# Four layers in one launch: a new order of the attention's steps, and a change in who does what

**Trace summary.** One profiled execution on the slowest core, in us unless ns is written; L12 is line 12 of the kernel. 1 busy time (PEld: TensorE's weight loads), 2 busy tenths in 40 slices (PEclk: granted clock), 3 DMA queues, 4 the chain that ended last, 5 costly groups with the idle time before them and its releaser, 6 DMA issues.

```text
span 1627.2 us, 43914 instructions
## 1 busy us (share of the span) xinstructions
PE 1431.1 (88%) x14426; PEld 989.2 (61%) x14426; DVE 1182.8 (73%) x2740; ACT 1007.2 (62%) x2283; POOL 948.0 (58%) x1421
## 2 busy tenths in 40 slices
PE   2999999999999999999597888888887899999997
PEld 1666666666666666666364455544444688888885
DVE  2477777777777777777598798988999566666664
ACT  2577777777777777777264333333332677777774
POOL 0155555555555555555588788888888344444443
PEclk7699999999999999999799899999999899999999
DMA  7000000000000000000000000000000000000000
GB/s 228 6 7 6 6 6 6 5 6 5 6 5 6 5 6 5 6 5 5 1 1 0 1 1 1 0 0 0 0 0 1 1 7 13 13 13 13 13 13 20
DMA packets 31928, 18.02 MB, mean 11 GB/s; under 512 B 2705, under 2 KB 30481, under 8 KB 31889
## 3 DMA queue, kind: packets, MB, share of 16 engines
q1 hardware_dynamic: 29008, 14.18, 3.1%
q10 hardware_dynamic: 2880, 3.35, 0.6%
HBM read 13.33 MB, written 4.19 MB: 11 GB/s over the span
## 4 chain that ended last, share of the span: by engine, by line
PE 52%; POOL 16%; issue 13%; ACT 9%; POOLq 4%; DVE 4%; SPq 2%; ACTq 1%; DVEq 0%; DMA 0%
PE bank L631 20%; PE bank L414 9%; PE bank L443 8%; ACT probs L756 8%; POOL kv L1390 7%; POOL rs L1305 3%; PE bank L423 3%; POOLq L1354 3%; POOL X L1355 3%; PE bank L432 3%; PE bank L407 2%; PE bank L401 2%; PE bank L463 1%; POOL rs L1304 1%; SPq L354 1%
## 5 line engine op out<-in xcount | busy, mean ns | idle before, releaser
L1026 DVE TENSOR_REDUCE m<-bank 128x8 f32<-128x1024 f32 x256 | 312.2, 1220 | 85.3 <-PE bank L401 74.5
L756 ACT ACTIVATE probs<-bank 128x1024 f32<-128x1024 f32 x256 | 248.2, 1022 | 182.4 <-PE bank L432 182.4
L1334 POOL TENSOR_TENSOR kx<-kT,cst 128x512 fp32r<-128x512 f32 x128 | 132.9, 1038 | 176.5 <-ACT kT L735 174.6
L738 ACT ACTIVATE qx<-bank,bqs,cst 128x128 f32<-128x128 f32 x512 | 195.1, 487 | 0.0
L443 PE MATMUL bank<-probs,vz 128*32 128x128 f32 x4096 | 140.1, 278 | 54.3 <-ACT probs L756 50.2
L1427 POOL TENSOR_TENSOR hal<-gated,hah 128x512 fp32r<-128x512 f32 x64 | 82.1, 1294 | 179.3 <-ACT hah L917 179.3
L861 ACT ACTIVATE kvh<-kv 128x720 fp32r<-128x720 f32 x64 | 51.4, 804 | 217.9 <-POOL kv L1390 211.2
L443 PEld LDWEIGHTS bank<-probs,vz 128*32 128x32 f32 x4096 | 105.7, 110 | 94.4 <-ACT probs L756 86.2
L1390 POOL TENSOR_TENSOR kv<-va,phi 128x1152 f32<-128x1152 f32 x64 | 148.3, 2317 | 9.2 <-DVE phi L1165 9.2
L1305 POOL TENSOR_TENSOR rs<-rs,half 128x1 f32<-128x1 f32 (+1 forms) x224 | 141.7, 632 | 17.6
L414 PE MATMUL bank<-qx,kT 32*128 32x512 f32 x1024 | 149.4, 654 | 0.0
(11 more groups left out here) (192 smaller groups left out, 3836.5 us busy)
## 6 DMA issues: line engine op xcount, KB each, us to landing
xTw<-in_xT SPq DMA_DIRECT2D x64, 64.0 KB, 1.8
X<-in_x SPq DMA_DIRECT2D x8, 512.0 KB, 10.3
out_y<-X SPq DMA_DIRECT2D x16, 256.0 KB, 2.3
w<-in_h1T ACTq DMA_DIRECT2D x1, 1024.0 KB, 9.6
w<-in_h2T ACTq DMA_DIRECT2D x1, 1024.0 KB, 12.4
cst<-in_cst SPq DMA_DIRECT2D x1, 392.0 KB, 3.5
w<-in_w3T ACTq DMA_DIRECT2D x1, 256.0 KB, 5.5
w<-in_w1T ACTq DMA_DIRECT2D x1, 256.0 KB, 5.9
```

Of the source, the lines that this page charges most:

```text
L738: last = act.activation(qx[r][:, j, :], PJ[:, 0:P], ACT.Identity, bias=bqs[b][:, j:j + 1], scale=cst[:, C_MQ + j:C_MQ + j + 1])
L756: act.activation(probs[b][:, 2 * half:2 * half + 2].rearrange("p g j q -> p (g j q)"), S[:, half * 1024:(half + 1) * 1024], ACT.Exp).then_ ...
L1026: dve.tensor_reduce(m32[b][:, 2 * half:2 * half + 2, 0:J], M.rearrange("p (g j k) -> p g j k", j=J, k=P), AX.X, ALU.max, negate=True).then ...
L1334: pool.tensor_tensor(kx[r][:], kT[r][:].unsqueeze(1).to_broadcast([P, J, P]), cst[:, C_MK:C_MK + J].unsqueeze(2).to_broadcast([P, J, P]), ...
```

**Timings so far.**

| | before |
|---|---|
| median of 3 executions | 1626.57 us (1625.15 to 1631.0) |
| the profiled execution | 1629.01 us, span 1627.2 us |
| TensorE busy | 1431.1 us (88%) |
| VectorE busy | 1182.8 us (73%) |
| ACT busy | 1007.2 us (62%) |
| GpSimd busy | 948.0 us (58%) |
| from 400 to 760 us (attention): TensorE, VectorE, ACT, GpSimd | 333.05, 265.80, 276.24, 201.76 us of 360 |
| from 960 to 1230 us (linear attention): the same | 226.71, 244.50, 98.80, 239.18 us of 270 |
| units of the attention from 100 to 700 us | 207 reductions (L1026), two per unit: 5.8 us per unit |

**Task.**

```python
x = _layernorm(x + attention(x))         # windows of 128 rows, twice ("local", "global"), 16 heads of 8
x = _layernorm(x + gated_ffn(x))
x = _layernorm(x + linear_attention(x))  # cumulative sums over the rows, 16 heads
x = _layernorm(x + ternary_ffn(x))
...
# attention, for each of the two weight sets:
q, k, v = heads(x @ proj @ W_in.T + b_in)
scores = q @ k.T / sqrt(8) + mask        # mask adds 1 above the diagonal
o = softmax(scores) @ v                  # then W_out, the two sets are fused, layernorm
...
# linear attention, with phi(x) = elu(x) + 1:
out = (phi(q) * cumsum(phi(k) * v)) / (phi(q) * cumsum(phi(k)) + eps)
```

**Patch.** The attention gets another order: for unit u TensorE now does the first half of the maximum's scores of u+1, the scores of u, the values of u-2, the second half of u+1, and only then the shift and mask of u. The shift of u uses maxima turned in the step before. The maximum is split into two bf16 parts (`split_max`), which lie in separate rows of one bf16 product (`turn_max`), and `pick_b`, which adds both, is bf16 also. ACT makes one scaled copy of the queries (`qs`) in place of four masked ones, and GpSimd masks it by heads (`mask_queries`). VectorE's steps are put in another order, and `Y` moves to the bank of `TR`. In the linear attention GpSimd works out only the scale and the shift of the norm (`scale3`), and ACT applies them to the tile (`norm3`).

```diff
-        c[:, C_PICK + j] = p % QUAD == j
+        c[:, C_PICK + j] = (p % QUAD == j) | (p % QUAD == 2 * J + j)
     for i in range(J - 1):
...
         kT = [st(f"kT{i}", [P, P]) for i in range(RING)]
+        qs = [st(f"qs{i}", [P, P]) for i in range(2)]
         qx = [st(f"qx{i}", [P, J, P]) for i in range(RING)]
         kx = [st(f"kx{i}", [P, J, P], F32R) for i in range(RING)]
         vz = [st(f"vz{i}", [P, G, 2, 2 * (QUAD + HD)]) for i in range(RING)]
-        m32 = [st(f"m32{i}", [P, G, QUAD]) for i in range(2)]
-        mxT = [st(f"mxT{i}", [P, P], F32R) for i in range(2)]
+        m16 = st("m16", [P, G, J])
+        m32 = [st(f"m32{i}", [P, G, QUAD], BF16) for i in range(2)]
+        mxT = [st(f"mxT{i}", [P, P], BF16) for i in range(2)]
...
         S, M, PJ, OB = banks[:, 0:4 * 512], banks[:, 4 * 512:6 * 512], psum[6], psum[7]
-        TR, TO, Y = psum[4][:, 0:P], psum[5][:, 0:P], psum[5][:, P:2 * P]
...
             def max_scores(u, r, half, w=0):
 
                 if half == 0:
-                    wait(pe, y_read, w)
                     pe.wait_ge(q_ready, u + 1)
                     pe.wait_ge(kx_ready, u + 1)
-                    wait(pe, onT_ready, u - 3)
+                    wait(pe, mxT_ready, u)
+                    wait(pe, y_read, w)
+                    wait(pe, onT_ready, u - 4)
                 else:
                     pe.wait_ge(m_read, 2 * u + 1)
...
             def turn_max(u, b):
-                pe.wait_ge(m_read, 2 * u + 2)
-                pe.transpose(TR, m32[b][:].rearrange("p g r -> p (g r)"), ident).then_inc(mT_done, 1)
+                pe.wait_ge(m_split, u + 1)
+                pe.matmul(TR, m32[b][:].rearrange("p g r -> p (g r)"), ident_b[:], start=True, stop=True).then_inc(mT_done, 1)
 
             def scores(u, r):
 
-                wait(pe, exp_done, 2 * u)
+                pe.wait_ge(qx_ready, u + 1)
                 for g in range(G):
+                    wait(pe, exp_done, 2 * (u - 1) + 1 + g // 2)
                     rows = slice(g * QUAD, (g + 1) * QUAD)
                     pe.matmul(S[:, g * 512:(g + 1) * 512], kT[r][rows, :], qx[r][rows].rearrange("p j q -> p (j q)"),
                               start=True, stop=False)
@@ -420,7 +426,7 @@
                 for j in range(J):
                     for g in range(G):
                         rows = slice(g * QUAD, (g + 1) * QUAD)
-                        pe.matmul(S[:, g * 512 + j * P:g * 512 + (j + 1) * P], pick_r[rows, j, :], mxT[b][rows, :],
+                        pe.matmul(S[:, g * 512 + j * P:g * 512 + (j + 1) * P], pick_b[rows, j, :], mxT[b][rows, :],
                                   start=False, stop=False)
 
...
                 mm.then_inc(t_done, 1)
 
-            def turn_back(u, w):
+            def turn_back(u, maxima):
 
                 pe.wait_ge(on_ready, u + 1)
                 wait(pe, onT_ready, u)
-                wait(pe, y_read, w)
+                pe.wait_ge(m_read, 2 * maxima)
                 pe.transpose(TO, on[:].rearrange("p g a e d -> p (g a e d)"), ident).then_inc(oT_done, 1)
 
-            def out_project(w):
+            def out_project(w, maxima):
                 pe.wait_ge(onT_ready, 2 * w + 2)
                 wait(pe, y_read, w)
+                pe.wait_ge(mxT_ready, maxima)
                 pe.matmul(Y, onT[0][:], wos[0][:], start=True, stop=False)
                 pe.matmul(Y, onT[1][:], wos[1][:], start=False, stop=True).then_inc(y_done, 1)
 
@@ -470,30 +477,29 @@
                 for b in range(2):
                     u, r = 2 * w + b, 2 * i + b
                     here, next_one = there(u, UNITS), there(u + 1, UNITS)
+                    if next_one:
+                        max_scores(u + 1, (r + 1) % RING, 0, w - 2 + b)
+                    if here:
+                        scores(u, r)
+                    if there(u - 2, UNITS):
+                        values(u - 2, b, (r - 2) % RING)
+                    if next_one:
+                        max_scores(u + 1, (r + 1) % RING, 1)
                     if here:
                         shift(u, b)
-                    if next_one:
-                        max_scores(u + 1, (r + 1) % RING, 0, w - 1 if b else 0)
-                    if here:
                         mask()
                     if there(u + 3, UNITS):
                         project(u + 3, 1 - b)
+                    maxima = u + 2 if next_one else UNITS
+                    if there(u - 3, UNITS):
+                        turn_back(u - 3, maxima)
+                    if next_one:
+                        turn_max(u + 1, 1 - b)
                     if there(u - 2, UNITS):
                         turn_sums(u - 2)
-                    if next_one:
-                        max_scores(u + 1, (r + 1) % RING, 1)
-                    if there(u - 1, UNITS):
-                        values(u - 1, 1 - b, (r - 1) % RING)
-                    if next_one:
-                        turn_max(u + 1, 1 - b)
                     if b == 0 and there(w - 2):
-                        out_project(w - 2)
-                    if there(u - 2, UNITS):
-                        turn_back(u - 2, w - 2 + b)
-                    if next_one:
...
                 act.wait_ge(qkv_done, u + 1)
                 wait(act, s_done, G * (u - 3))
                 act.activation(kT[r][:], PJ[:, P:2 * P], ACT.Identity, bias=bq[b][:, 1:2]).then_inc(k_ready, 1)
-                act.activation(qr[r][:], PJ[:, 0:P], ACT.Identity, bias=bqs[b][:, J:J + 1], scale=cst[:, C_SC:C_SC + 1])
-                for j in range(J):
-                    last = act.activation(qx[r][:, j, :], PJ[:, 0:P], ACT.Identity, bias=bqs[b][:, j:j + 1],
-                                          scale=cst[:, C_MQ + j:C_MQ + j + 1])
-                last.then_inc(q_ready, 1)
+                act.activation(qr[r][:], PJ[:, 0:P], ACT.Identity, bias=bqs[b][:, 0:1], scale=cst[:, C_SC:C_SC + 1])
+                wait(act, qx_ready, u - 1)
+                act.activation(qs[r % 2][:], PJ[:, 0:P], ACT.Identity, bias=bqs[b][:, 0:1],
+                               scale=cst[:, C_SC:C_SC + 1]).then_inc(q_ready, 1)
 
             def read_values(u, r):
...
 
+            def norm3(t, i):
+                act.activation(tile_of(X, t), z3[i][:], ACT.Identity, bias=shift3[i][:, 0:1], scale=rs3[i][:, 0:1]).then_inc(x3_ready, 1)
+
             def batch3(n):
                 for k in range(PER_BATCH):
                     t = PER_BATCH * n + k
@@ -874,8 +880,11 @@
                         features(t + 2, k + 2)
                     if there(t - 1):
                         read_o3(t - 1)
+                    wait(act, l_scale, t - 1)
                     if there(t + 3):
                         read_x3(t + 3)
+                    if there(t - 2):
+                        norm3(t - 2, k % 2)
                     if there(t + 4):
                         stage_x3(t + 4, k)
...
-            def reduce_max(u, b, half):
+            def reduce_max(u, half):
                 dve.wait_ge(m_done, 2 * u + half + 1)
-                dve.tensor_reduce(m32[b][:, 2 * half:2 * half + 2, 0:J],
+                dve.tensor_reduce(m16[:, 2 * half:2 * half + 2, :],
                                   M.rearrange("p (g j k) -> p g j k", j=J, k=P),
                                   AX.X, ALU.max, negate=True).then_inc(m_read, 1)
+
+            def split_max(u, b):
+
+                dve.wait_ge(m_read, 2 * u + 2)
+                dve.tensor_copy(m32[b][:, :, 0:J], m16[:]).then_inc(m_high, 1)
+                dve.wait_ge(m_high, u + 1)
+                dve.tensor_tensor(m32[b][:, :, 2 * J:3 * J], m16[:], m32[b][:, :, 0:J], ALU.subtract).then_inc(m_split, 1)
 
             def read_max(u, b):
                 dve.wait_ge(mT_done, u + 1)
@@ -1078,21 +1098,24 @@
                     u = 2 * w + b
                     next_one = there(u + 1, UNITS)
                     if next_one:
-                        reduce_max(u + 1, 1 - b, 0)
-                    if there(u - 2, UNITS):
-                        normalise(u - 2)
+                        reduce_max(u + 1, 0)
+                    if b == 1 and there(w - 2):
+                        fused_stats(w - 2)
                     if next_one:
-                        reduce_max(u + 1, 1 - b, 1)
-                        read_max(u + 1, 1 - b)
-                    if there(u - 2, UNITS):
-                        copy_back(u - 2, b, w - 1)
-                    if b == 0 and there(w - 2):
-                        fuse(w - 2)
-                        fused_stats(w - 2)
+                        reduce_max(u + 1, 1)
+                        split_max(u + 1, 1 - b)
                     if b == 0 and there(w - 3):
                         residual_stats(w - 3)
                     if b == 1 and c is not None:
                         low_w4(c)
+                    if there(u - 3, UNITS):
+                        copy_back(u - 3, 1 - b, w - 2 + b)
+                    if next_one:
+                        read_max(u + 1, 1 - b)
```

(79 more changed lines are left out.)

**Estimate beforehand.** The prediction took the TensorE–VectorE round to bound attention, and GpSimd, then VectorE, the linear attention. Plus 30 and minus 40 us summed to minus 10: 1615 us, range 1560 to 1665.

**Outcome.** Slower: a run takes 5.0% more time than it did.

The changed kernel takes 1707.84 us (median of 4 executions, 1705.77 to 1709.83) against 1628.12 us before: the ratio is 1.0497, with a 95% interval of 1.048 to 1.0513. It is 80 us slower. The profiled execution took 1706.94 us.

A forecast was written before the change was run, and what follows sets the result against it.

The forecast's parts named there:

- plus 30 us in the attention: Attention: a tile comes to 12.1 us against 11.6, plus 30 us over 64 tiles, wrong by tens of them either way.
- minus 40 us in the linear attention: Linear attention: part of GpSimd's norm goes to ACT, VectorE becomes the limit; 0.6 us less per tile over 64 tiles.
- a plain unit of 5.1 us: Attention: a unit without output projection or weight split takes about 5.1 us instead of 5.45.
- a round with VectorE: Attention: TensorE, though 93% busy, follows a round with VectorE from one first half to the next; 5.8 us per unit.
- slower end: Attention: scores and values do not overlap at all, fuse lies wholly on the round; 12.6 us per tile, kernel 1655 us.
- the shift and normalise: Attention: the shift leaves the round and normalise no longer delays the second reduction; the prediction gave no separate size.
- The output projection's place: Attention, every other unit: projection waits for mxT, next first half for fuse, residual statistics precede mxT; about 1.5 us.
- the statistics ahead: Attention, every other unit: residual statistics stand ahead of mxT; counted within the about 1.5 us for projection and fuse.
- GpSimd's own room: Attention: GpSimd, with 1 us more per unit, still fits; estimate 9.8 us per tile.

**Why the prediction was wrong.**

The forecast was 1615 us (1560 to 1665), from plus 30 us in the attention and minus 40 us in the linear attention. The kernel took 1707.8 us: about plus 102 and minus 22.

Some words for what follows. The attention works through 128 units, two per tile. In each, TensorE works out the scores for the maximum in two halves; VectorE reduces each, the maxima are turned by TensorE, and VectorE copies them to SBUF (mxT). Every second unit also has an output projection, whose result VectorE adds up (fuse), and every fourth has the weight split, in which VectorE splits weights of the last layer. A plain unit has neither.

**Main cause of the slower kernel.** The split of the maximum into two bf16 parts makes the kernel slower. Its two VectorE operations stand between the second reduction and the turned maxima, on the round from one first half to the next that sets the pace of the attention. With the maximum in one part, and everything else as changed, the kernel took 1612.7 us in place of 1707.8: 95 us, more than the whole loss of 80. About 61 of them are the longer round (0.48 us per unit, 128 units), and about 35 the granted clock, which fell to half again and again while TensorE waited and stayed full without the split. Filling TensorE's idle time with useless products, the split left in, gave 35 us (1673.2 us). Put into the kernel before by itself, the split cost 56 us (1683.3 against 1626.9), and the masking on GpSimd nothing (1628.1). That is shown by taking the part out and by putting it in alone.

**The step that failed: a plain unit of 5.1 us.** The prediction said that TensorE follows a round with VectorE through first half, reduction, second half, second reduction, turned maxima and mxT; every run bears that out. It put a plain unit at 5.1 us, 0.35 less than before, with 0.35 us for the split in it. A plain unit took 5.66 us in the steady part, 0.56 us too much, which over 128 units is some 72 us. The split's own price is only 0.11 us of that: 5.66 against 5.20 without it, 0.46 us. Some 0.2 us of the 0.46 come from one operation of the split that runs beside GpSimd's norm in most plain units (where it takes 0.17 us the unit takes 5.45 to 5.53). Where the weight split follows, the price is 0.60. A tile came to 12.8 us at full clock, and to 13.2 with the clock's falls (834.3 us over 63 steps from tile to tile); the forecast had 12.1, and 12.6 for its slower end.

The larger part of the miss is that the new order gains less than was counted. Without the split the forecast leaves 4.75 us, 0.70 less than before; the run without the split took 5.20, 0.27 less. Before, a plain unit goes from the first half at 403.42 us to the next one:

```profile
408.89 0.45 PE L401 MATMUL bank<-kx,qr 32*128 32x512 f32 x2
```

Held beside the unit without the split (411.62 to 416.82 us), its parts are these. From mxT to the next first half it is 0.50 us in place of 1.27, and the second reduction starts 0.14 us sooner behind its half: 0.91 us gained, where the sum had 1.15 for the shift and normalise (what is left of it when the other terms are taken out). The second half comes 2.30 us after the first in place of 1.80, 0.50 us lost, where the sum had 0.45. And from the second reduction to mxT it is 1.86 us in place of 1.72, 0.14 us lost, which the sum did not have.

**The clock was not in the sum.** The prediction took every duration at full clock, as the rows before had it. In the changed kernel a unit behind a weight split took 8.36 us in place of 6.84, in 24 of 32 such places, at 0.50 of full speed for a part of it; that is 35 us. The Trainium skill, page "TensorE: Matmul & The Clock Gate", section "HAM oscillation — how this bites in real kernels", tells of a loop in which TensorE waits for data on each pass and starts each pass at the lower clock. The trace agrees in part: the clock fell in most passes (0.94 of the full clock from 100 to 700 us), but behind waits of 1.40 us for VectorE, where that section's waits for DMA last 3 to 5 us, and in the stretch looked at TensorE worked another 1.06 us at full clock before it fell.

**The output projection's place was named, and its price at full clock was not too low.** 1.5 us were forecast for waiting for mxT, for fuse behind it and for the statistics ahead; such a unit took 1.0 to 1.2 us more than a plain one (6.67 and 6.84 against 5.66). With the result in a bank that the first half does not need, the kernel took 1656.4 us, 51 us less; that is not the place alone, since plain units got 0.23 us shorter too and the clock fell more seldom. It overlaps with what the split costs, since both make TensorE wait and so move the clock; the two are not to be added. What each would give with the other already mended was not run. Together the terms come near the measured time: to the plus 30 forecast, the plain unit adds some 72 us and the clock 35, while the output projection, cheaper than forecast, takes off some 26 and the earlier start of the attention 11; that is plus 100, where 102 were measured.

**The order as a whole is not the cause, but it is no gain either.** With the order of before and the other parts, the kernel took 1748.0 us, 40 us more than with the new one. There the split collides with GpSimd: in one unit its operations took 0.43 and 0.96 us beside GpSimd's masks, where both can take 0.17. In the new order they are held up more seldom (0.22 and 0.18 us on average). The prediction had looked at GpSimd's own room only, and that did suffice. The Trainium skill, page "SBUF — State Buffer", section "Who interferes with whom", says that VectorE shares its second pair of ports with GpSimd, that a cast can take the pair for its whole instruction, and that a VectorE operation with two inputs in SBUF contends with a GpSimd operation that reads SBUF. The trace of that run agrees: the split's subtraction ended at 403.02 us, GpSimd's mask at 402.99. Without the split, the new order's attention ended about where it did before (last fuse at 803.7 against 799.4 us): what plain units gained, the others lost.

**The linear attention gained 22 us, not 40.** GpSimd did set the pace, its norm did go, and VectorE did become the limit, at 97% busy. But a tile took 5.54 us before (348.8 us over 63 steps from tile to tile), not 5.6, and 5.19 us after (326.9 us), not the 5.0 that VectorE's busy time alone would give. VectorE's work per tile hardly changed: its features now run beside GpSimd's difference of keys and values and take 961 ns in place of 445, while its own difference takes 521 in place of 970. What was left out is that VectorE is not busy all the time (97%). The timeline after shows the features beside GpSimd's difference, and GpSimd's products that wait for the features:

```profile
1154.39 0.96 POOL L1438 TENSOR_TENSOR kvl<-kv,kvh 128x360 fp32r<-128x360 f32 x1
...
1154.64 0.99 DVE L1188 SCALAR_TENSOR_TENSOR phi<-ex,relu 128x256 f32<-128x256 f32 x1
...
1155.80 2.32 POOL L1430 TENSOR_TENSOR kv<-va,phi 128x1152 f32<-128x1152 f32 x1 [0.45 <-DVE phi L1188]
```

**What to carry to other kernels.**

Find the round that sets the pace, and price each operation put on it by its whole way there, waits included, times the count of rounds: two operations of 0.17 us cost 0.48 us per unit and 61 us in all. Do the same for what is taken off the round: add it up from one turn of the round to the next, segment by segment, and not only by the piece that leaves. Work that shortens another engine's queue is free only as long as it does not hold up operations that run beside it, as the second masking did here once the split stood beside it (1748.0 us), so look at what will run at the same time, not only at what each engine has left. Where TensorE is close to full and gets new waits, keep room in the sum for the clock (35 us here).

**What the runs showed of the hardware.**

VectorE's cast and subtraction of 128x16, 0.17 us each at best, took 0.43 and 0.96 us in a unit where GpSimd multiplied 128x512 elements beside them, and ended within 0.03 us of GpSimd's operations. VectorE's reductions from PSUM kept their 1.21 to 1.23 us beside the same masks. TensorE's granted clock fell to half behind a wait of 1.40 us in most passes, not in all, and in the stretch shown was full again 3.4 us later. With that wait filled by useless products, or without the split, where the wait is 0.88 us, it stayed at 1.00 from 100 to 700 us.
